# Two graph attentions: who makes the weighted rows and weighted one-hots of the last fifteen groups

## The chip, the core and the metric

The kernel runs on one core of a Trainium2 chip. The metric is the device time of one launch in microseconds (us), the median of several runs. TensorE (PE) multiplies matrices into PSUM, VectorE (DVE) and ScalarE (ACT) read SBUF and PSUM, GpSimd (POOL) works on SBUF and issues the indirect fetches, SyncE (SP) issues the other transfers. Each engine works through its own list of instructions in order and meets the others at semaphores.

## The reference

Four graph layers follow each other on 6250 nodes of 128 features and 106250 edges; the change touches the attentions of the second and third. The second has four heads:

```python
m = x_l[s] + x_r[d]
m = jnp.where(m >= 0, m, NEG_SLOPE * m)
e = jnp.einsum('ehc,hc->eh', m, att)
seg_max = jax.ops.segment_max(e, d, num_segments=N)
e = jnp.exp(e - seg_max[d])
denom = jax.ops.segment_sum(e, d, num_segments=N)
alpha = e / denom[d]
out = jax.ops.segment_sum(alpha[:, :, None] * x_l[s], d, num_segments=N)
```

The third has one head: `e = leaky_relu(a_src[src] + a_dst[dst], 0.2)`, the same softmax over the edges of a node, and `out = segment_sum(alpha[:, None] * h[src], dst)`.

## The kernel before

The edges are sorted by destination and cut into R = 126 groups of G = 7 tiles of P = 128 edges. `attend` (L1719 on) is called twice: attend1 with four heads (`two_sided`) and attend2 with one. Both are unrolled into 142 steps (`last_step`). A step g scores group g and sums group g - 15 (`LAG`), since the softmax weights of nine groups (a chunk, `CG`) are known only some steps after their scores. The table rows of the edges' other ends are fetched by GpSimd into a ring of 19 groups (`rows`).

Summing group g takes three engines. In attend1, ScalarE makes `hot` (one-hot of the destination, L1952 and L1955), VectorE makes `msg` (rows times weights, L2027, `message`), and TensorE multiplies the two (`sums`, L1872). In attend2, VectorE makes `hot` already weighted (seven instructions, L2017, `weighted_hot`), from differences that TensorE puts into PSUM (`fill_d`, L1838, fed by SP's `rel8`), and TensorE multiplies it with the fetched rows. VectorE then adds the seven products onto `acc` (`additions`, L2047): four after the first half of the multiplications, three after the second. Ahead of them it loads the seven node offsets from SBUF into its registers (L2033). The first half of a group's multiplications waits until the four additions of the group before are done, the second half for the last three.

On VectorE a step is: message or weighted hot of group g - 15, additions of group g - 16, in the first 126 steps also the mixing and scoring of group g, and in six steps of nine one piece of the softmax of a chunk (`local_max` L2055 on, `carry_max`, `whole_max`, `local_sum` L2107 on, `carry_sum`, `weights`). `weights` ends with the weights `p` (L2137); TensorE turns them into PSUM (`turn_alpha`, L1909); in attend1 VectorE reads them there, in attend2 ScalarE copies them into `alpha` in SBUF (`alpha_back`, L1969). Chunk 13, the last, is groups 117 to 125; its pieces fall into steps 126 to 131. From step 126 on no group is fetched, mixed or scored.

Of the kernel before, what the change touches and what calls it, by code (L numbers as in the profile page):

```python
# [17 lines left out]
P = 128  # L18
N = 6250
E = 106250  # L20
D = 128
NB = 50
NP = NB * P
G = 7
R = 126
# [5 lines left out]
CG = 9  # L31
# [6 lines left out]
CT = CG * G  # L38
RING = 19
LAG = 15  # L40
# [8 lines left out]
ALU = mybir.AluOpType  # L49
# [77 lines left out]
def landed(g, slots):  # L127

    return 16 * (G * (g // slots) + min(G, TD - g * G))
# [1591 lines left out]
def attend(nc, c, o, name, table, table_w, window, window_w, acc, heads, att):  # L1721
# [5 lines left out]
    two_sided = att is not None  # L1727
# [2 lines left out]
    nb = len(banks)  # L1730
    halves = ((0, 4), (4, G))
    last_step = R + LAG + 1

    with stage(nc, name) as st:
        rows = st.sb("rows", [P, RING, G, table_w])
# [4 lines left out]
        sc = st.sb("sc", [P, 2, CT * heads])  # L1740
        if two_sided:
            msg = st.sb("msg", [P, 2, G, D])
        else:
            alpha = st.sb("alpha", [P, 2, CT * heads])
        fl, low = st.sb("fl", [NR, 2, 4, P]), st.sb("low", [NR, 4, P])
        mf, mb, p = (st.sb(n, [NR, A, P]) for n in ("mf", "mb", "p"))
        edge, cr = st.sb("edge", [NR, 2, A]), st.sb("cr", [NR, 2, A])
# [7 lines left out]
        else:  # L1755
# [18 lines left out]
            st.sem(n) for n in ("turned", "edges_out", "edges_turned", "carries_out", "carries_turned", "factor_spread",  # L1774
                                "fade_ready", "exp_in", "exp_ready", "weighed", "alpha_turned", "alpha_ready"))

        by_head = lambda t, n: t[:, n].rearrange("p (a r) -> p a r", a=A)
        of_group = lambda t, g: t.rearrange("p (h t) -> p t h", h=heads)[:, (g % CG) * G:(g % CG + 1) * G, :]
        added_before = lambda g: 1 + g * G + (g + CG - 1) // CG

        def chunk_at(g, k):
            n, left = divmod(g - k, CG)
            return n - 1 if left == 0 and 1 <= n <= NCH else None

        with nc.Block() as block:
            @block.gpsimd
            def _(pool):
                for g in range(R):
# [5 lines left out]
                    for t in range(g * G, min(g * G + G, TD)):  # L1794
# [2 lines left out]
                            bass.IndirectOffsetOnAxis(ap=o.other[:, t:t + 1].bitcast(U32), axis=0)  # L1797
                        ).then_inc(fetched[g % RING], 16)

            @block.sync  # L1800
            def _(sp):
                for g in range(-1, last_step):
                    if g + 1 < R:
                        if g + 1 >= 2:
                            sp.wait_ge(squared_t, g)
                        sp.dma_start(rel_all[:, (g + 1) % 2, :], spread_row(o.rel_flat[g + 1], W)
                                     ).then_inc(rel_in[(g + 1) % 2], 16)
                    if 0 <= g < R:
                        _, base = nc.values_load_multi_w_load_instructions(
                            o.base[0:1, g * 8:g * 8 + 8], engines=[sp.engine], min_val=0, max_val=N,  # L1810
                            skip_runtime_bounds_check_because="keys are node numbers")
                        if g >= 3:
                            sp.wait_ge(expanded, nb * (g - 2))
                        with nc.allow_non_contiguous_dma(reason="a row of one value per node"):
                            for j in range(G):
                                sp.dma_start(win[:, g % 3, j, :], window[bass.ds(base[j], P), :]).then_inc(win_in[g % 3], 16)
                    d = g - LAG + 1
                    if not two_sided and 0 <= d < R:
                        if d >= 3:
                            sp.wait_ge(filled, d - 2)  # L1820
                        sp.dma_start(rel8[:, d % 3, :], o.rel_rows[d]).then_inc(rel8_in[d % 3], 16)
                    n = chunk_at(g + 1, 0)
                    if n is not None:
                        if n >= 2:
                            sp.wait_ge(weighed, n - 1)
                        for b in range(B):
                            sp.dma_start(fl[b * CT:(b + 1) * CT, n % 2].rearrange("r f e -> r (f e)"),
                                         o.flags[n * CT:(n + 1) * CT].rearrange("t f e -> t (f e)")
                                         ).then_inc(flags_in[n % 2], 16)

            @block.tensor
            def _(pe):
# [27 lines left out]
                        mm.then_inc(expanded, 1)  # L1860

                def sums(g):
                    pe.wait_ge(hot_ready, g + 1)
                    if two_sided:
                        pe.wait_ge(msg_ready, g + 1)
                    else:
                        pe.wait_ge(fetched[g % RING], landed(g, RING))
                    for j0, j1 in halves:
                        pe.wait_ge(added, added_before(g) - (G - j1 if g else 0))
                        for j in range(j0, j1):  # L1870
                            what = msg[:, g % 2, j, :] if two_sided else rows[:, g % RING, j, 0:D]
                            mm = pe.matmul(ps_sum[:, j, :], what, hot[:, g % 2, j, :], start=True, stop=True)  # L1872
                        mm.then_inc(summed, 1)
# [38 lines left out]
                for g in range(last_step):  # L1912
                    k0, k1, k2, k3, k4, k5 = (chunk_at(g, k) for k in range(6))
                    if g < R:
                        expand(g)
                    if k0 is not None:
                        turn_scores(k0)
                    if k1 is not None:
                        turn_edges(k1, 0)
                    if k2 is not None:  # L1920
                        turn_carries(k2, 0)
                    if not two_sided and 0 <= g - LAG + 1 < R:
                        fill_d(g - LAG + 1)
                    if 0 <= g - LAG < R:
                        sums(g - LAG)
                    if k3 is not None:
                        turn_edges(k3, 1)
                    if k4 is not None:
                        turn_carries(k4, 1)
                        spread_factor()  # L1930
                    if k5 is not None:
                        turn_alpha(k5)

            @block.scalar
            def _(act):
# [28 lines left out]

                def alpha_back(n):
                    act.wait_ge(alpha_turned, n + 1)
                    if n >= 2:
                        act.wait_ge(hot_ready, (n - 1) * CG)
                    act.copy(alpha[:, n % 2], ps_alpha(n)).then_inc(alpha_ready, 1)  # L1969

                one_hot_t(0)
                for g in range(last_step):
                    if chunk_at(g, 3) is not None:
                        exponents(chunk_at(g, 3))
                    if not two_sided and chunk_at(g, 6) is not None:
                        alpha_back(chunk_at(g, 6))
                    if g + 1 < R:
                        one_hot_t(g + 1)
                    if two_sided and 0 <= g - LAG + 1 < R:
                        one_hot(g - LAG + 1)  # L1980

            @block.vector
            def _(dve):
# [35 lines left out]

                def message(g):  # L2020
                    dve.wait_ge(alpha_turned, g // CG + 1)
                    dve.wait_ge(fetched[g % RING], landed(g, RING))
                    if g >= 2:
                        dve.wait_ge(summed, 2 * (g - 1))
# [119 lines left out]
                for g in range(last_step):  # L2144
                    k0, k1, k2, k3, k4, k5 = (chunk_at(g, k) for k in range(6))
                    adds = additions(g - LAG - 1)
                    if 0 <= g - LAG < R:
                        (message if two_sided else weighted_hot)(g - LAG)
                    next(adds, None)
                    if g < R:  # L2150
# [705 lines left out]
```

## Time and profile before

| | |
|---|---|
| median of 3 runs | 8643.58 us (8639.19 to 8659.22) |
| span of the profiled execution | 11206.2 us |
| PE, DVE, ACT, POOL busy in it | 52%, 47%, 19%, 54% |
| attend1 ends, attend2 ends (us in the span) | 6885, 8496 |

The profiled execution is longer than the timed ones. Where engines wait for transfers in the main loops, the profile shows waits of some ten microseconds. The shares are means over stages with different limits, so the stretch that is changed is read by itself.

### The profile page before, as it was taken

Reading aid. Unit: us, or ns where it says so; the run is one execution under the profiler, and the core shown is the slowest. Engines: PE = TensorE matmul, PEld = TensorE weight load, DVE = VectorE, ACT = ScalarE, POOL = GpSimd, SP = SyncE. Lnnn points to the kernel's source line nnn. Section 1 sums busy time; section 2 is a strip of 40 time slices with the busy share of each in tenths; the row PEclk is TensorE's granted clock in tenths of the full one; section 3 lists DMA queues with packets and bytes.
Section 4 is the critical chain, followed back from the end, with each engine's and each line's share of the span. In section 5 each row is a group of like instructions: output and inputs, shape, how many; then the busy total and the mean of one; then the engine's idle time right before and its main releaser. Section 6 shows DMA issues by size and latency. Waiting matters only on the chain. (4 is left out here: it accounts for less than half of the span.)

```text
span 11206.2 us, 124019 instructions
## 1 busy us (share of the span) xinstructions
PE 5773.8 (52%) x32444; PEld 5100.8 (46%) x32444; DVE 5220.5 (47%) x16881; ACT 2132.6 (19%) x4701; POOL 6057.7 (54%) x6231
## 2 busy tenths in 40 slices
PE   6555555777761266652555554365663333333333
PEld 5444444776661255542554544355552333333333
DVE  7545554444454266662555555244444333333334
ACT  1111111111111255541333344111111000000000
POOL 2555554555557544444444442555552666656664
PEclk8555556777775566666777776555555556565556
DMA  1000003565541133333333333233321222221111
GB/s 32 9 9 8 9 3 107 173 176 172 171 141 31 47 101 103 106 86 95 91 94 89 95 92 45 56 64 64 65 60 31 46 46 47 47 50 46 46 46 46
DMA packets 994448, 797.39 MB, mean 71 GB/s; under 512 B 425298, under 2 KB 867712, under 8 KB 993760
## 3 DMA queue, kind: packets, MB, share of 16 engines
q1 hardware_dynamic: 538308, 378.36, 13.0%
q0 software_dynamic: 211104, 354.07, 12.8%
q10 hardware_dynamic: 244600, 60.13, 2.4%
q8 instruction: 153, 2.51, 0.1%
q14 instruction: 283, 2.32, 0.1%
HBM read 696.34 MB, written 95.58 MB: 71 GB/s over the span
## 5 line engine op out<-in xcount | busy, mean ns | idle before, releaser
L1677 PE MATMUL conv_ps_sum<-conv_hot,conv_rows 128*128 128x128 f32 x3528 | 755.0, 390 | 1605.1 <-DVE conv_hot L1611 1002.8
L1677 PEld LDWEIGHTS conv_ps_sum<-conv_hot,conv_rows 128*128 128x128 f32 x3528 | 691.6, 293 | 1666.9 <-DVE conv_hot L1611 1080.3
L582 POOL DMA_INDIRECT payload_src<-load_src_pay,load_src_at_i x879 | 897.3, 1021 | 855.9 <-DVE load_src_at_i L546 601.9
L1795 POOL DMA_INDIRECT attend_rows<-xl_table,dst_other x879 | 829.8, 944 | 891.8 <-DVE attend_msg L2027 609.2
L1139 POOL DMA_INDIRECT scores_rows<-kv_table,scores_idx x882 | 843.7, 957 | 701.1 <-DVE scores_prod L1249 313.2
L1795 POOL DMA_INDIRECT attend_rows<-h_table,dst_other x879 | 830.1, 944 | 633.6 <-PE attend_ps_sum L1872 243.1
L1582 POOL DMA_INDIRECT conv_rows<-x_table,dst_other x879 | 836.8, 952 | 603.5 <-issue 247.8
L1582 POOL DMA_INDIRECT conv_rows<-conv_table,dst_other x879 | 837.1, 952 | 467.6 <-issue 247.5
L1624 DVE TENSOR_TENSOR acc<-acc,conv_ps_sum 128x128 f32 x1008 | 291.2, 289 | 1695.0 <-DMA attend_rows<-h_table,dst_other 822.6
L1855 PE MATMUL attend_ps_x<-attend_win,attend_hot_t 128*128 128x136 f32 (+1 forms) x3528 | 759.6, 322 | 421.1 <-issue 210.9
L713 POOL DMA_INDIRECT payload_dst<-place_dst_pay,place_dst_at_i x585 | 569.4, 973 | 577.5 <-DVE place_dst_at_i L857 394.1
L1855 PEld LDWEIGHTS attend_ps_x<-attend_win,attend_hot_t 128*128 128x128 f32 x3528 | 677.0, 264 | 427.0 <-issue 408.0
L1872 PE MATMUL attend_ps_sum<-attend_hot,attend_rows 128*128 128x128 f32 x1764 | 412.4, 424 | 438.9 <-DVE acc L2047 329.9
L2047 DVE TENSOR_TENSOR acc<-acc,attend_ps_sum 128x128 f32 x1764 | 504.2, 286 | 258.6 <-remote 92.2
L1872 PEld LDWEIGHTS attend_ps_sum<-attend_hot,attend_rows 128*128 128x128 f32 x1764 | 378.3, 324 | 522.4 <-issue 521.7
L1872 PE MATMUL attend_ps_sum<-attend_hot,attend_msg 128*128 128x128 f32 x1764 | 339.6, 358 | 522.0 <-DVE acc L2047 465.2
L1872 PEld LDWEIGHTS attend_ps_sum<-attend_hot,attend_msg 128*128 128x128 f32 x1764 | 301.4, 260 | 567.7 <-issue 532.0
L1190 PE MATMUL scores_ps_len<-const_ident,scores_length 128*128 128x128 f32 x1764 | 396.5, 413 | 289.3 <-ACT scores_hidden L1118 169.7
L1992 DVE SCALAR_TENSOR_TENSOR attend_mix<-attend_ps_x,att_wide 128x408 f32<-128x408 f32 x378 | 181.4, 484 | 740.6 <-DMA spill<-scores_rows 582.3
L1941 ACT ACTIVATE attend_hot_t<-attend_rel_all,const_minus_lane 128x896 f32<-128x896 bf16 x252 | 261.6, 1038 | 1321.8 <-DMA spill<-scores_rows 965.1
L1190 PEld LDWEIGHTS scores_ps_len<-const_ident,scores_length 128*128 128x128 f32 x1764 | 368.3, 316 | 307.9 <-issue 307.9
L771 PE MATMUL place_dst_ps_look<-place_dst_tab,place_dst_lo_t 128*128 128x50 f32 x1176 | 247.9, 394 | 457.5 <-issue 319.0
(469 smaller groups left out, 14765.2 us busy)
## 6 DMA issues: line engine op xcount, KB each, us to landing
attend_win<-xr_table SPq DMA_DIRECT2D x882, 68.0 KB
scores_win<-q_table ACTq DMA_DIRECT2D x882, 64.0 KB
spill<-scores_rows SPq DMA_DIRECT2D x126, 448.0 KB
place_dst_rows<-spill SPq DMA_DIRECT2D x126, 448.0 KB
attend_rel_all<-rel_flat_dst SPq DMA_DIRECT2D x252, 224.0 KB
place_dst_key_all<-key_rows_dst SPq DMA_DIRECT2D x84, 448.0 KB
x_nodes<-early_keys SPq DMA_DIRECT2D x42, 448.0 KB
place_dst_low_all<-low_rows_dst SPq DMA_DIRECT2D x84, 224.0 KB
```

The source lines that it names most:

```text
L582: pool.indirect_dma_start(o.payload, bass.IndirectOffsetOnAxis(ap=at_i[:, t:t + 1].bitcast(U32), axis=0), pay[:, t, :], None).then_inc(sca ...
L713: pool.indirect_dma_start(o.payload, bass.IndirectOffsetOnAxis(ap=at_i[:, t:t + 1].bitcast(U32), axis=0), pay[:, t, :], None).then_inc(sca ...
L1139: pool.indirect_dma_start(rows[:, s, j, :], None, table, bass.IndirectOffsetOnAxis(ap=idx[:, s, j:j + 1].bitcast(U32), axis=0)).then_inc(g ...
L1190: mm = pe.matmul(ps_len[:, j, :], length[:, s, j:j + 1].to_broadcast([P, P]), c.ident[:], start=True, stop=True)
L1582: pool.indirect_dma_start(rows[:, g % deep, t % G, :], None, table, bass.IndirectOffsetOnAxis(ap=o.other[:, t:t + 1].bitcast(U32), axis=0) ...
L1624: dve.tensor_tensor(at, at, ps_sum[:, n, j, :], ALU.add).then_inc(added, 1)
L1677: mm = pe.matmul(ps_sum[:, g % near, j, :], rows[:, g % deep, j, :], hot[:, g % near, j, :], start=True, stop=True)
L1795: pool.indirect_dma_start(rows[:, g % RING, t % G, :], None, table, bass.IndirectOffsetOnAxis(ap=o.other[:, t:t + 1].bitcast(U32), axis=0) ...
L1855: mm = pe.matmul(ps_x[:, bank, at:at + window_w], hot_t[:, g % 2, j, :], win[:, g % 3, j, :], start=True, stop=not two_sided)
L1872: mm = pe.matmul(ps_sum[:, j, :], what, hot[:, g % 2, j, :], start=True, stop=True)
L1941: act.activation(out, rel_all[:, g % 2, :].rearrange("p (j e) -> p j e", e=P), ACT.Square, bias=c.minus_lane[:, 0:1]).then_inc(squared_t, 1)
L2047: dve.tensor_tensor(at, at, ps_sum[:, j, :], ALU.add).then_inc(added, 1)
```

## The change

In both attentions GpSimd makes the product for groups 111 to 125 (`tail = R - LAG`), after its last fetch in its own list. In attend1 it reads rows and weights from SBUF, so ScalarE now copies the weights of chunks 12 and 13 out of PSUM there too, and VectorE's three own messages of chunk 12 (108 to 110) wait for that copy. In attend2 GpSimd compares the column numbers with the edge's offset and multiplies by the weight, seven instructions a group; TensorE's `fill_d` and SP's `rel8` loads of these groups fall away. TensorE's sums wait for `tail_ready` instead.

```diff
+    tail = R - LAG
+    tail_chunk = tail // CG
-        else:
-            alpha = st.sb("alpha", [P, 2, CT * heads])
+        alpha = st.sb("alpha", [P, 2, CT * heads])
...
+                def tail_message(g):
+                    pool.wait_ge(alpha_ready, g // CG - tail_chunk + 1)
+                    pool.wait_ge(fetched[g % RING], landed(g, RING))
+                    pool.wait_ge(summed, 2 * (g - 1))
+                    r = rows[:, g % RING, :, 0:heads * C].rearrange("p g (h d) -> p g h d", h=heads)[:, :, :, 0:D // heads]
+                    w = of_group(alpha[:, (g // CG) % 2], g).rearrange("p g (h o) -> p g h o", o=1).to_broadcast(
+                        [P, G, heads, D // heads])
+                    pool.tensor_tensor(msg[:, g % 2].rearrange("p g (h d) -> p g h d", h=heads), r, w,
+                                       ALU.mult).then_inc(tail_ready, 1)
+
+                def tail_hot(g):
+                    pool.wait_ge(alpha_ready, g // CG + 1)
+                    pool.wait_ge(summed, 2 * (g - 1))
+                    w = of_group(alpha[:, (g // CG) % 2], g)
+                    for j in range(G):
+                        t = g * G + j
+                        ins = pool.tensor_scalar(hot[:, g % 2, j, :], c.column[:], o.rel[:, t:t + 1], w[:, j, :],
+                                                 ALU.is_equal, ALU.mult)
+                    ins.then_inc(tail_ready, 1)
+
+                for g in range(tail, R):
+                    (tail_message if two_sided else tail_hot)(g)
...
-                    if not two_sided and 0 <= d < R:
+                    if not two_sided and 0 <= d < tail:
...
-                    if not two_sided and 0 <= g - LAG + 1 < R:
+                    if not two_sided and 0 <= g - LAG + 1 < tail:
                         fill_d(g - LAG + 1)
...
+                    if g >= tail:
+                        pe.wait_ge(tail_ready, g - tail + 1)
+                    elif two_sided:
                         pe.wait_ge(msg_ready, g + 1)
...
-                    if not two_sided and chunk_at(g, 6) is not None:
+                    if chunk_at(g, 6) is not None and (not two_sided or chunk_at(g, 6) >= tail_chunk):
                         alpha_back(chunk_at(g, 6))
...
                 def message(g):
                     dve.wait_ge(alpha_turned, g // CG + 1)
+                    if g // CG >= tail_chunk:
+                        dve.wait_ge(alpha_ready, g // CG - tail_chunk + 1)
...
-                    if 0 <= g - LAG < R:
+                    if 0 <= g - LAG < tail:
                         (message if two_sided else weighted_hot)(g - LAG)
```

## Rows read from the trace of the kernel before

**Rows 1.** The page's head: span of the profiled execution.

```profile
span 11206.2 us, 124019 instructions
```

**Rows 2.** By stretch: length, busy us (instructions) of PE, PEld, DVE, ACT, POOL; PEclk.

```profile
6802.87:6846.66 43.79, 24.07 (x103) 20.59 (x102) 35.11 (x104) 22.20 (x58) 0.00 (x0) 0.52 0.00 1
6846.66:6885.60 38.94, 24.07 (x126) 21.15 (x126) 29.01 (x80) 22.83 (x57) 0.00 (x0) 0.75 0.00 1
8408.65:8450.89 42.24, 26.95 (x119) 21.31 (x118) 33.99 (x130) 0.72 (x3) 0.00 (x0) 0.71 0.00 1
8450.89:8496.50 45.61, 32.75 (x142) 25.36 (x142) 36.01 (x134) 0.00 (x0) 0.00 (x0) 0.66 0.01 1
```

**Rows 3.** Timeline, attend1's last steps: start, length, engine, line, [idle before, releaser].

```profile
6846.66 1.09 DVE L2027 TENSOR_TENSOR attend_msg<-attend_rows,attend_ps_alpha 128x896 f32<-128x896 f32 x1 [0.78 <-PE attend_ps_alpha L1909]
...
6851.75 1.55 DVE L2047 TENSOR_TENSOR acc<-acc,attend_ps_sum 128x128 f32 x4
...
6871.13 1.55 DVE L2047 TENSOR_TENSOR acc<-acc,attend_ps_sum 128x128 f32 x4
6872.82 3.33 PE L1872 MATMUL attend_ps_sum<-attend_hot,attend_msg 128*128 128x128 f32 x14 [0.55 <-DVE acc L2047]
6873.92 1.08 DVE L2027 TENSOR_TENSOR attend_msg<-attend_rows,attend_ps_alpha 128x896 f32<-128x896 f32 x1
6876.18 2.15 ACT L1952 ACTIVATE attend_hot<-const_column,dst_rel 128x128 f32<-128x128 f32 x7 [0.65 <-PE attend_ps_sum L1872]
6878.37 1.04 ACT L1955 ACTIVATE attend_hot<-attend_hot,const_ones 128x896 f32<-128x896 f32 x1
6878.79 1.54 DVE L2047 TENSOR_TENSOR acc<-acc,attend_ps_sum 128x128 f32 x4
6882.20 1.55 DVE L2047 TENSOR_TENSOR acc<-acc,attend_ps_sum 128x128 f32 x4 [0.54 <-DVE acc L2047]
```

**Rows 4.** Line 2033, the register load ahead of the additions: ns min/median/max.

```profile
L2033 DVEq TENSOR_LOAD <-dst_base x252: 593/596/613, 5335.3 to 8492.8; - x126
```

**Rows 5.** Timeline, attend2's last steps.

```profile
8450.65 0.21 ACT L1969 COPY attend_alpha<-attend_ps_s 128x63 f32<-128x63 f32 x1 [21.25 <-PE attend_ps_s L1909]
...
8457.60 1.55 DVE L2047 TENSOR_TENSOR acc<-acc,attend_ps_sum 128x128 f32 x4
...
8490.17 1.54 DVE L2047 TENSOR_TENSOR acc<-acc,attend_ps_sum 128x128 f32 x4
8493.58 1.55 DVE L2047 TENSOR_TENSOR acc<-acc,attend_ps_sum 128x128 f32 x4 [0.54 <-DVE acc L2047]
```

**Rows 6.** Groups of GpSimd's instructions in the whole span: count, busy us, mean ns.

```profile
L2593 POOL TENSOR_TENSOR update_xb<-x_nodes,bias 128x640 f32<-128x640 f32 x10 | 15.3, 1537 | 140.2 <-POOLq L82 119.9 <-DVE update_y L2642 20.3
L2256 POOL TENSOR_TENSOR softmax_e<-softmax_e,acc 126x896 f32<-126x896 f32 x7 | 14.3, 2095 | 0.0
...
L234 POOL TENSOR_SCALAR_AFFINE_SELECT const_before<-const_ones 128x128 f32<-128x128 f32 x1 | 0.3, 293 | 0.1
```

**Rows 7.** An earlier stage, both engines at work: timeline; then all of line 2627.

```profile
4948.70 1.53 POOL L2598 TENSOR_TENSOR update_h<-update_h,ln_g 128x640 f32<-128x640 f32 x1
4948.86 1.40 DVE L2627 TENSOR_SCALAR update_ve<-update_mv 128x5 f32<-128x5 f32 x1
4950.31 1.54 POOL L2600 TENSOR_TENSOR update_h<-update_h,ln_b 128x640 f32<-128x640 f32 x1
4950.52 0.82 DVE L2642 TENSOR_TENSOR update_y<-update_ps_y,update_xb 128x640 f32<-128x640 f32 x1
...
L2627 DVE TENSOR_SCALAR update_ve<-update_mv x40: 169/171/1400, 4925.5 to 8559.7; 128x5 f32<-128x5 f32 x40
```

**Rows 8.** Timeline, attend1's `local_sum` step: sums of group 114, then a VectorE piece.

```profile
6826.47 3.33 PE L1872 MATMUL attend_ps_sum<-attend_hot,attend_msg 128*128 128x128 f32 x14 [2.87 <-DVE acc L2047]
...
6830.10 0.42 DVE L2112 TENSOR_TENSOR attend_mf<-attend_mf,attend_mb 126x256 f32<-126x256 f32 x1
```

More of the change, by code:

```diff
@@ L1775, in attend @@
                                 "fade_ready", "exp_in", "exp_ready", "weighed", "alpha_turned", "alpha_ready"))
+        tail_ready = st.sem("tail_ready")
         by_head = lambda t, n: t[:, n].rearrange("p (a r) -> p a r", a=A)
@@ L1862, in sums @@
                 def sums(g):
-                    pe.wait_ge(hot_ready, g + 1)
-                    if two_sided:
+                    if two_sided or g < tail:
+                        pe.wait_ge(hot_ready, g + 1)
+                    if g >= tail:
+                        pe.wait_ge(tail_ready, g - tail + 1)
+                    elif two_sided:
                         pe.wait_ge(msg_ready, g + 1)
-                    else:
+                    if not two_sided:
                         pe.wait_ge(fetched[g % RING], landed(g, RING))
@@ L1966, in alpha_back @@
                     act.wait_ge(alpha_turned, n + 1)
-                    if n >= 2:
+                    if not two_sided and n >= 2:
                         act.wait_ge(hot_ready, (n - 1) * CG)
```

## The prediction

> **What bounds the kernel now.** The change reaches only the end of each attention, so I read three views in this order: the busy times by stretch, to see who is full there; the timeline of the clean steps at the very end, for the length of a step and what ends each wait; then the rows of GpSimd, for the price of what moves to it. The span is 11206.2 us [rows 1] and the median of the runs 8643.58 us; the two differ by waits for transfers in the main loops. In the last steps of both attentions hardly a transfer runs and GpSimd does nothing at all [rows 2], so I take a microsecond there as a microsecond of the timed runs, make the sum against 11206.2 and carry the difference over.
>
> VectorE is busy 34 to 36 of 42 to 46 us in three of the four stretches and 29 of 39 in the other [rows 2], and what is left is short gaps between its linked instructions. In attend1 the clean steps go message, four additions, three additions, without a pause longer than 0.2 us. From the first addition of group 117 (6851.75) to that of 124 (6878.79) it takes 27.04 us, 3.86 for each of 7 groups [rows 3]. In attend2 the same groups take 8490.17 - 8457.60 = 32.57 us, 4.65 each [rows 5]. There VectorE is the bound.
>
> The rows also hold a step without message or hot: the last one. From group 124's additions to 125's it takes 6882.20 - 6878.79 = 3.41 us, and 8493.58 - 8490.17 = 3.41 in attend2. Both end a gap of 0.54 us in front of the additions [rows 3, 5]. That gap is the register load, 0.596 us on VectorE's own queue [rows 4], which otherwise passes under the message. So taking the 1.08 us message away brings the load into the open, and a step loses 3.86 - 3.41 = 0.45 us in attend1 and 4.65 - 3.41 = 1.24 in attend2, not the whole of what moved.
>
> **What is late next.** TensorE's first half waits for the four additions of the group before, and the next four additions wait for that half. Additions ending at 6872.68 let the multiplications start at 6872.82. These 14 passes take 3.33 us at the low clock, so the first half (8 of them) takes 1.90 [rows 3]. The chain is 1.55 + 0.14 + 1.90 + 0.10 for the semaphore (my estimate, under the 0.14 seen the other way) = 3.69 us. At the high clock the register load decides, with 3.41. The granted clock is 0.75 in attend1's last stretch, half way between the two levels, and 0.66 in attend2's, a third of the way [rows 2]. ScalarE's one-hot in attend1 takes 6879.41 - 6876.18 = 3.23 us [rows 3], below both.
>
> **The price on GpSimd.** A two-input product of 896 columns takes 2.10 us and one of 640 takes 1.54, hence 2.18 ns a column and 0.145 us fixed [rows 6]. The message has 896 columns, so I take 2.10 us; that its operands are strided and repeated is not in those rows, but at anything under 3.4 us it stays behind VectorE and costs nothing. The weighted one-hot has no row. Below, the one-input instruction of 128 columns stands at 0.29 us; above, two operations each priced like a product, 0.145 + 2 x 128 x 2.18 ns = 0.70. I take 0.42, a product of 128 columns (0.145 + 0.28), the middle kind: seven make 2.94 us a group, under 3.41.
>
> **Softmax steps (126 to 131), six in each attention.** Sums of the next group run beside the softmax piece, so only VectorE counts: 0.5 us less in attend1 (1.08 - 0.60), 1.22 in attend2 (seven hots at the step difference above), together 3.0 and 7.3 us.
>
> **Against it: the two engines block each other.** While GpSimd multiplies from 4948.70 to 4950.23, a VectorE tensor_scalar that has a median of 0.171 us takes 1.40 and ends at 4950.26, with GpSimd; an addition of a PSUM and an SBUF tensor right after it takes its 0.82 us beside GpSimd unhindered [rows 7]. The Trainium skill, page "SBUF — State Buffer", section "Who interferes with whom", has the same as a rule: the two engines share one port pair as an exclusive lock, held for a whole instruction, and a VectorE instruction with two SBUF inputs or in a 2-port mode needs it, one with a single SBUF input outside those modes doesn't. The trace agrees (1.40 against 0.82).
>
> Here the additions and the mixing have one input in PSUM and are free of it. The softmax pieces are not: scans of flags and weights, sums of forward and backward parts. GpSimd starts group g's message when the sums of group g - 2 end, which is in the middle of such a piece: sums of 114 end at 6829.80, and at 6830.10 VectorE adds two SBUF tensors [rows 8]. With a message from 6829.9 to 6832.0 in the way it would wait 1.9 us. Of six pieces the last two are free, since GpSimd's next group needs the last chunk's weights. Of the other four I count 2.2 hit at 1.9 us: 4.2 us in attend1, between 0 and 4 x 2.1 = 8.4. In attend2 the instructions are short and let go after 0.42; I take 1.5 us, between 0 and 4 x 2.
>
> **Hand-over to chunk 13.** In attend1 the message of 117 begins at 6846.66, when the weights are in PSUM, and its additions at 6851.75 [rows 3]. After: a copy by ScalarE (0.21 us for 63 columns [rows 5], 252 here; 0.2 to 0.84, I take 0.42), GpSimd 2.10, the first half 0.14 + 1.90 + 0.10, two hops of 0.1: additions at 6851.5, 0.2 earlier, at the high clock 1.1; I take 0.6. In attend2 the weights are copied by 8450.86; seven one-hots to 8453.8, then 2.14 and a hop: additions at 8456.0 instead of 8457.60 [rows 5], 1.6 us earlier.
>
> **Clean steps, seven intervals.** Attend1: 27.04 less 7 x 3.69 to 7 x 3.41 is 1.2 to 3.2; half way by its clock, 2.2. Attend2: 32.57 less the same is 6.7 to 8.7; a third of the way, 7.4.
>
> **Small.** Messages 108 to 110 wait for the copy too: 0 to 0.5 us, since transfers and the mixing bound those steps; I take 0.2. `fill_d`, the `rel8` loads and ScalarE's `alpha_back` ahead of its next one-hot lie beside other work: nothing. GpSimd has no fetch left to delay in these stretches [rows 2].
>
> **Sum.** Attend1: 3.0 + 0.6 + 2.2 - 4.2 - 0.2 = 1.4 us. Attend2: 7.3 + 1.6 + 7.4 - 1.5 = 14.8. Together 16.2 us: the profiled span 11190.0, the median 8643.6 - 16.2 = 8627.4 us. Nearly all of it is attend2.
>
> **The rivals.**
>
> (A) The engines hardly block each other and TensorE is granted the high clock: attend1 3.0 + 1.1 + 3.2 = 7.3, attend2 at 0.29 us a one-hot 7.3 + 3.4 + 8.7 = 19.4, 26.7 in all, 8617 us. For it: at the low clock two of the four pieces in attend2 are over before the sums end. Against it: rows 7 show the block in full length. The Trainium skill, page "GPSIMD Engine Reference", section 4.1, calls one-input work on GpSimd roughly line-rate, which would be an estimate on this side; no row has a one-hot on GpSimd.
>
> (B) GpSimd becomes attend2's bound. At 0.70 us a one-hot a group takes 4.9, the nine from 117 on end at 8450.9 + 44.1 = 8495.0, and additions of 125 come at 8497.1 instead of 8493.58: 3.5 us lost where I count 9.0 gained. With the blocking at its worst (8.4 and 4) attend1 gives 3.0 + 0.2 + 1.2 - 8.4 - 0.5 = -4.5 and attend2 7.3 - 3.5 - 4 = -0.2: 8648 us. With the middle blocking it is 1.4 + 7.3 - 3.5 - 1.5 = 3.7 gained, 8640.
>
> (C) Slower: the same place with a worse price. The nine groups cost 63 one-hots; the kernel loses 17.3 us from about 1.03 us each on (8450.9 + 64.9 + 2.1 is 24.4 past 8493.5, against 1.4 + 5.8 gained elsewhere). At 1.2 us it would be 8450.9 + 75.6 + 2.1, 35 late, 28 lost: 8671 us. For it: two scalars that change per partition have no row on GpSimd. Against: its 128-column row is 0.29.
>
> (D) It doesn't do what it says: GpSimd's fetches run into step 126, and its products come late. GpSimd shows no busy time from 6802.87 and from 8408.65 on [rows 2], so this would need the timed runs to differ; then the time stays at 8643.
>
> **How the numbers follow.** Forecast 0.50 (8622 to 8633), A 0.27 (8614 to 8624), B 0.15 (8633 to 8650), C 0.06, D 0.02. This kernel's measurement tells about 0.2% from no change, 17.3 us, so the line lies at 8626.3 and cuts the forecast: 0.18 of its 0.50 fall below. Faster 0.18 + 0.27 = 0.45; slower 0.06 and a little for runs that scatter, 0.08; the same 0.47. The range goes from A's 8616 to B's worst, 8648.
>
> **What would show it.** Right: no message and no L2017 of groups 111 on under VectorE, one-hots of 0.3 to 0.5 us under GpSimd, gaps of 0.5 us in front of the additions in the clean steps, which take 3.4 to 3.7 us in both attentions, and single softmax instructions in attend1 drawn out to 2 us. Wrong: one-hots above 0.5 us with additions waiting for TensorE and that for GpSimd (B, C); softmax pieces as long as before (A); attend1 gaining as much as attend2.

## The result, and the profile after

| | us, median (lowest to highest) | ratio to before, 95% interval |
|---|---|---|
| before, 16 runs | 8643.16 (8638.70 to 8659.22) | |
| after, 16 runs | 8659.77 (8655.12 to 8666.45) | 1.0018 (1.0011 to 1.0024) |

The change costs 16.6 us where I forecast 16.2 gained. The span of the profiled execution is 8659.9 us; that of the kernel before was 11206.2 [rows 1], so below the stages of before are taken from two later profiles of the same code (spans 8659.6 and 8645.0).

First the price. All instructions of the two new lines in the profile of after (ns min/median/max, from when to when):

```profile
L1819 POOL TENSOR_SCALAR attend_hot<-const_column,dst_rel,attend_alpha x105: 780/791/992, 6232.4 to 6320.6; 128x128 f32<-128x128 f32 x105
...
L1810 POOL TENSOR_TENSOR attend_msg<-attend_rows,attend_alpha x15: 1738/1742/1751, 4975.6 to 5053.7; 128x896 f32<-128x896 f32 x15
```

A one-hot takes 0.79 us, seven of them 5.4. The message takes 1.74, less than the 2.10 of [rows 6].

Stretches like those of [rows 2] (columns as there; in attend1 they begin earlier). Two lie in attend1, two in attend2:

```profile
4957.00:5016.00 59.00, 36.25 (x221) 32.54 (x220) 47.08 (x126) 30.09 (x71) 21.62 (x18) 0.75 0.12 29
5016.00:5065.40 49.40, 29.95 (x152) 26.34 (x150) 27.39 (x93) 29.03 (x73) 15.65 (x9) 0.74 0.00 1
6230.40:6274.10 43.70, 26.54 (x135) 23.56 (x134) 28.48 (x108) 0.72 (x3) 35.66 (x45) 0.66 0.02 4
6274.10:6331.40 57.30, 26.50 (x126) 24.03 (x126) 19.48 (x68) 0.00 (x0) 47.27 (x62) 0.62 0.00 0
```

In the last stretch VectorE's 36 busy us [rows 2] have become 19.5, and GpSimd is busy for 47.3 of 57.3. The load has moved and the bound has moved with it. The timeline of after shows the steps, for attend2 as in [rows 5]:

```profile
6272.32 0.21 ACT L1998 COPY attend_alpha<-attend_ps_s 128x63 f32<-128x63 f32 x1 [18.38 <-PE attend_ps_s L1938]
6272.64 48.73 POOL L1819 TENSOR_SCALAR attend_hot<-const_column,dst_rel,attend_alpha 128x128 f32<-128x128 f32 x63 [6.73 <-ACT attend_alpha L1998]
...
6280.23 1.55 DVE L2078 TENSOR_TENSOR acc<-acc,attend_ps_sum 128x128 f32 x4 [3.91 <-PE attend_ps_sum L1901]
...
6283.53 3.28 PE L1901 MATMUL attend_ps_sum<-attend_hot,attend_rows 128*128 128x128 f32 x14 [2.06 <-POOL attend_hot L1819]
6285.74 1.55 DVE L2078 TENSOR_TENSOR acc<-acc,attend_ps_sum 128x128 f32 x4 [2.63 <-PE attend_ps_sum L1901]
...
6321.42 3.36 PE L1901 MATMUL attend_ps_sum<-attend_hot,attend_rows 128*128 128x128 f32 x14 [3.22 <-POOL attend_hot L1819]
6323.64 1.55 DVE L2078 TENSOR_TENSOR acc<-acc,attend_ps_sum 128x128 f32 x4 [3.46 <-PE attend_ps_sum L1901]
6325.38 1.13 DVE L2078 TENSOR_TENSOR acc<-acc,attend_ps_sum 128x128 f32 x3 [0.20 <-DVE acc L2078]
6331.41 3.48 DVE L2394 TENSOR_SCALAR acc<-acc,bias 128x6250 f32<-128x6250 f32 x1 [4.89 <-PEq L82]
```

GpSimd runs the 63 one-hots of the last nine groups in a row without a pause (48.73 us), TensorE waits for it and VectorE for TensorE. VectorE is no brake on them: it is idle for two thirds of that stretch, and the shortest one-hot still takes 0.78 us. From the additions of 117 to those of 125 it takes 43.41 us (6280.23 to 6323.64), where before took 32.57 + 3.41 [rows 5]. And between the last addition and the next stage there are 4.89 us, 1.3 in the kernel before.

For attend1 as in [rows 3], a step at either clock, and VectorE's pieces beside GpSimd's messages:

```profile
4985.81 1.74 POOL L1810 TENSOR_TENSOR attend_msg<-attend_rows,attend_alpha 128x896 f32<-128x896 f32 x1 [3.06 <-PE attend_ps_sum L1901]
...
4986.49 1.08 DVE L2094 COPY attend_edge<-attend_mf 126x2 f32<-126x2 f32 x1
...
4994.89 1.59 DVE L2121 COPY attend_run_max<-attend_state 2x2 f32<-2x2 f32 x1
...
5007.94 1.61 DVE L2140 COPY attend_edge<-attend_mf 126x2 f32<-126x2 f32 x1
...
5033.98 1.55 DVE L2078 TENSOR_TENSOR acc<-acc,attend_ps_sum 128x128 f32 x4 [1.00 <-PE attend_ps_sum L1901]
...
5035.68 2.17 PE L1901 MATMUL attend_ps_sum<-attend_hot,attend_msg 128*128 128x128 f32 x14 [1.07 <-DVE acc L2078]
...
5037.40 1.55 DVE L2078 TENSOR_TENSOR acc<-acc,attend_ps_sum 128x128 f32 x4 [0.55 <-DVE acc L2078]
...
5048.47 1.55 DVE L2078 TENSOR_TENSOR acc<-acc,attend_ps_sum 128x128 f32 x4 [1.00 <-PE attend_ps_sum L1901]
...
5050.17 3.33 PE L1901 MATMUL attend_ps_sum<-attend_hot,attend_msg 128*128 128x128 f32 x14 [0.55 <-DVE acc L2078]
...
5052.35 1.55 DVE L2078 TENSOR_TENSOR acc<-acc,attend_ps_sum 128x128 f32 x4 [1.00 <-PE attend_ps_sum L1901]
```

At the high clock (14 passes in 2.17 us) a step is 3.42 us and ends with the register load's gap of 0.55; at the low clock (3.33 us) it is 3.88, no better than the 3.86 of [rows 3], because TensorE's first half comes 2.18 us after its start. Three copies of two columns take 1.1 to 1.6 us instead of 0.16 or 0.17; each lies beside a message that GpSimd began at 4985.81, 4994.71 and 5007.78.

### The profile page after: what moved, and what is told of

Its sections match the earlier page's. It is cut to its first block and busy times, and to the rows that moved or that the text cites. A ratio compares the mean times of both kernels' runs of the same rounds, so it can differ in the third digit from the quotient of the medians.

```text
span 8659.9 us, 123930 instructions
## 1 busy us (share of the span) xinstructions
PE 5418.0 (63%) x32414; PEld 4834.3 (56%) x32414; DVE 5190.3 (60%) x16761; ACT 2126.9 (25%) x4703; POOL 6172.0 (71%) x6351
## 5 line engine op out<-in xcount | busy, mean ns | idle before, releaser
L1677 PE MATMUL conv_ps_sum<-conv_hot,conv_rows 128*128 128x128 f32 x3528 | 825.0, 425 | 1248.9 <-issue 1182.3
L1677 PEld LDWEIGHTS conv_ps_sum<-conv_hot,conv_rows 128*128 128x128 f32 x3528 | 760.9, 326 | 1312.4 <-issue 1257.0
L460 PE MATMUL load_src_ps_look<-load_src_running,load_src_one_lo_t 128*128 128x50 f32 x1764 | 435.0, 349 | 0.0
L1884 PE MATMUL attend_ps_x<-attend_rows,const_ident 128*128 128x136 f32 x1764 | 414.8, 323 | 0.0
L460 PEld LDWEIGHTS load_src_ps_look<-load_src_running,load_src_one_lo_t 128*128 128x128 f32 x1764 | 390.7, 274 | 0.0
L1190 PE MATMUL scores_ps_len<-const_ident,scores_length 128*128 128x128 f32 x1764 | 318.3, 352 | 90.1 <-ACT scores_hidden L1118 88.5
L502 ACT COPY load_src_running<-load_src_ps_run 128x50 f32<-128x50 f32 x882 | 176.7, 200 | 785.7 <-PE load_src_ps_run L453 781.4
```

Of the source, the lines that this page charges most:

```text
L460: pe.matmul(ps_look[:, j, 0:HB], one_lo_t[:, s, j, :], running[:, k, :], start=True, stop=True).then_inc(looked, 1)
L1677: mm = pe.matmul(ps_sum[:, g % near, j, :], rows[:, g % deep, j, :], hot[:, g % near, j, :], start=True, stop=True)
L1884: mm = pe.matmul(ps_x[:, bank, at:at + window_w], c.ident[:], rows[:, g % RING, j, :], start=False, stop=True)
```

## The experiments

**Which attention?** `only_attend1` and `only_attend2` keep the change in one of the two: `tail = R` in the other. `before_again` is the kernel before.

> The kernel before once more, for a profile whose span is near the timed runs (the first one's was 11206 us). All theories: a span of 8640 to 8660 us and clean steps as before, 3.8 to 3.9 us in attend1 and 4.6 to 4.7 in attend2. Theory 3 (the loss lies outside the two tails, in code that only moved) expects the tails of this profile to last as long as those of the changed kernel, 82 us from group 110's additions on in attend1 and 90 in attend2; theories 1 and 2 expect some 82 and 86 or less.

> GpSimd makes the products of attend1 alone; attend2 as before. Theory 1 (GpSimd's one-hot of 0.79 us makes attend2's tail its own, 5.6 us a group): attend1 neither gains nor loses, since in the changed kernel's trace the steps take 3.42 us at the high clock, 3.88 at the low one, and three softmax instructions are drawn out by 0.9, 1.4 and 1.4 us: 8640 to 8646 us. Theory 2 (the blocking between GpSimd and VectorE is the loss): most of the 16 us are here, 8651 or more. Theory 3: about half of the loss, wherever the products are.

> GpSimd makes the weighted one-hots of attend2 alone; attend1 as before. Theory 1: all of the loss, 8656 to 8663 us. Theory 2: under 8650. Theory 3: about half.

`before_again` gave 8661.35 us in one run, level with the highest of before's 27 runs on that chip (8635.90 to 8661.31, median 8640.29). `only_attend1` gave 8638.80 us, ratio 0.9997 (0.9988 to 1.0006), `only_attend2` 8661.69, 1.0022 (1.0013 to 1.0031). So attend2 makes the loss. But by the profiles attend2 is only 1201.9 us long in `only_attend2` and 1197.9 in after, against 1195.6 in `before_again`: 2 to 6 us of more than 16.

**Is it the one-hot or GpSimd?** `rows_both` gives attend2's tail the form of attend1's: ScalarE makes plain one-hots, GpSimd one product of rows and weights a group.

```diff
-                    (tail_message if two_sided else tail_hot)(g)
+                    tail_message(g)
...
-                            what = msg[:, g % 2, j, :] if two_sided else rows[:, g % RING, j, 0:D]
+                            what = msg[:, g % 2, j, :] if two_sided or g >= tail else rows[:, g % RING, j, 0:D]
```

> Attend2's tail made as attend1's: ScalarE makes plain one-hots, GpSimd one product of rows and weights a group (1.74 us in place of seven times 0.79), TensorE multiplies the two. Theory 1: attend2's clean steps fall to 3.4 to 3.9 us, under the 4.65 of before, and the kernel comes out 5 to 10 us under the kernel before: 8633 to 8639. Theory 2: the product blocks VectorE's softmax pieces by 1.4 us each, so attend2 gains less than 3 us. Theory 3: as slow as the changed kernel.

8624.60 us, 0.9982 (0.9973 to 0.9991): 15.7 us faster than before, and 35 below the 8659.77 of the change, though that was taken on another chip. In its timeline GpSimd needs 1.69 us a group, and the clean steps of attend2 are those I had forecast for the change itself:

```profile
6268.98 1.55 DVE L2069 TENSOR_TENSOR acc<-acc,attend_ps_sum 128x128 f32 x4 [0.55 <-DVE acc L2069]
6269.47 2.15 ACT L1972 ACTIVATE attend_hot<-const_column,dst_rel 128x128 f32<-128x128 f32 x7
6269.60 1.69 POOL L1809 TENSOR_TENSOR attend_msg<-attend_rows,attend_alpha 128x896 f32<-128x896 f32 x1 [1.54 <-PE attend_ps_sum L1892]
...
6272.40 1.55 DVE L2069 TENSOR_TENSOR acc<-acc,attend_ps_sum 128x128 f32 x4 [0.54 <-DVE acc L2069]
```

Here a step takes 3.42 us, and from the additions of 117 to those of 125 it takes 28.6 us. By the profiles attend2 lasts 1178.4 us, against 1195.6 and 1192.5 in the kernel before. The idea was right and the division of the work was wrong.

**Where is the rest of the 16 us?** Three kernels on another chip (before there 8638.02, 8630.81 to 8644.52): the change once more, the kernel before profiled once more, and `hots_beside`, the whole kernel before to which GpSimd's 105 one-hots are added, into a tile of their own.

```diff
+                if not two_sided:
+                    for g in range(R - LAG, R):
...
+                            ins = pool.tensor_scalar(hot2[:, g % 2, j, :], c.column[:], o.rel[:, t:t + 1], w[:, j, :],
+                                                     ALU.is_equal, ALU.mult)
```

> The kernel before, whole, and in attend2 GpSimd makes the 105 weighted one-hots of groups 111 to 125 as in the change, but into a tile of their own that nobody reads; VectorE still makes the ones that are used. It costs an instruction on GpSimd with nobody waiting for it, and asks whether the instructions alone lengthen the run. Theory 1 (the loss is GpSimd's price in attend2's chain, 0.79 us a one-hot, and nothing else): nobody waits, so 8640 us, within 6, attend2 1195 to 1199 us long. Theory 2 (GpSimd's one-hots hold up VectorE's own instructions): attend2 longer than 1200 by the profile, VectorE's seven hots and scans drawn out, 8650 or more. Theory 3 (a program that holds these GpSimd instructions runs its earlier stages slower, by some 14 us, wherever nobody waits for them): attend2 as in theory 1, but 8650 to 8660, with the stretch up to attend1 near 3868 us. All: one-hots of 0.75 to 0.83 us.

> The changed kernel once more, with a profile of its own. By the profiles so far its attend2 is 2 us longer than that of the kernel before and its attend1 2 us shorter, so theory 1 (the rest of the 16.6 us is an accident of the one load of the program, or of the one profile) has it come back at 8640 to 8650 us here. Theory 3 (the earlier stages are slower in this program, every time) has it at 8655 to 8665, with the stretch up to attend1 at 3865 to 3872 us.

> The kernel before, profiled as the last of four on the chip, where the earlier profile of it was the first and 20 us above its median. If the first launch on a chip is what was slow, 8636 to 8648 us here, and the stretch up to attend1 near 3847 us instead of 3867, the rest as it was (1197, 68, 1196 and 2332 us). If each first launch of a program is slow, 8655 to 8665 again.

`after_again` repeats the loss: 8656.65 us, 1.0021 (1.0012 to 1.0030). `before_last` gave 8646.72 in one run. `hots_beside`, where nobody reads GpSimd's tiles, is the slowest: 8666.45, 1.0032 (1.0021 to 1.0044). Its timeline at attend2's end shows why, and it isn't VectorE's instructions:

```profile
6266.60 5.60 POOL L1811 TENSOR_SCALAR attend_hot<-const_column,dst_rel,attend_alpha 128x128 f32<-128x128 f32 x7 [1.63 <-issue]
...
6271.86 0.28 DVE L2127 TENSOR_TENSOR attend_mf<-attend_mf,attend_mb 63x128 f32<-63x128 f32 x1
...
6287.50 48.73 POOL L1811 TENSOR_SCALAR attend_hot<-const_column,dst_rel,attend_alpha 128x128 f32<-128x128 f32 x63 [9.38 <-ACT attend_alpha L1984]
...
6324.92 1.90 DVE L2032 TENSOR_SCALAR attend_hot<-attend_ps_d,attend_alpha 128x128 f32<-128x128 f32 x7
...
6332.34 1.13 DVE L2062 TENSOR_TENSOR acc<-acc,attend_ps_sum 128x128 f32 x3 [0.20 <-DVE acc L2062]
6346.28 3.48 DVE L2378 TENSOR_SCALAR acc<-acc,bias 128x6250 f32<-128x6250 f32 x1 [12.81 <-PEq L82]
```

VectorE's seven hots take 1.90 us beside GpSimd, its addition of two SBUF tensors 0.28, its steps 4.59, each as without it: no blocking that counts (theory 2 falls). But the next stage starts 12.81 us after VectorE's last addition and 10.05 after GpSimd's last one-hot (6287.50 + 48.73 = 6336.23). In the profiles of after, `after_again`, `only_attend1`, `only_attend2`, `rows_both`, `hots_beside` and `price_split` there are eleven ends of an attention up to which GpSimd computes; in each this lag is 10.0 to 10.1 us, whatever it computed. Between the stages the program has only the end of the block, the clearing of semaphores and a barrier of all engines (L81, L82); what GpSimd does there for 10 us stays open. In after the lag reaches past VectorE's end by 4.9 - 1.3 = 3.6 us in attend2, and by 2.9 - 1.3 = 1.6 in attend1.

That explains 5 us. About 10 more lie far in front, in line 582, where GpSimd scatters payloads by 879 indirect transfers. All of its instructions, in four profiles: `before_last`, after, `rows_both` and `hots_beside`.

```profile
L582 POOL DMA_INDIRECT payload_src<-load_src_pay,load_src_at_i x879: 952/958/1584, 160.4 to 1316.7; - x176
```

```profile
L582 POOL DMA_INDIRECT payload_src<-load_src_pay,load_src_at_i x879: 963/969/1622, 160.1 to 1326.6; - x176
```

```profile
L582 POOL DMA_INDIRECT payload_src<-load_src_pay,load_src_at_i x879: 952/958/1583, 160.3 to 1314.4; - x176
```

```profile
L582 POOL DMA_INDIRECT payload_src<-load_src_pay,load_src_at_i x879: 963/969/1622, 160.1 to 1328.5; - x176
```

Each transfer takes 11 ns longer, 9.7 us for 879, in a stage that is bound by GpSimd's issue, and the stage ends 10 us later. The change touches nothing there. The like scatters of line 713 stay at 952/958 in all four. In `hots_beside` the lag (12.81 - 1.3) and this loop (12) make up 23 of the 28 us that it costs.

**What in the program slows line 582?** Kernels on a third chip (before 8650.52, 8639.47 to 8661.39). `one_hot_beside` is the kernel before with one GpSimd one-hot added, `many_products` with 105 GpSimd products of 128 columns in place of `hots_beside`'s, and `scalar_first` is the change with one tensor_scalar among the constants.

```diff
...
+                    pool.tensor_scalar(hot2[:, 0, 0, :], c.column[:], o.rel[:, 0:1], w[:, 0, :],
+                                       ALU.is_equal, ALU.mult).then_inc(beside, 1)
```

```diff
+                            ins = pool.tensor_tensor(hot2[:, g % 2, j, :], c.column[:], c.ones[:], ALU.mult)
```

```diff
+                pool.tensor_scalar(c.ones[:], c.ones[:], 1.0, 1.0, ALU.mult, ALU.mult).then_inc(ones_ready, 1)
+                pool.wait_ge(ones_ready, 2)
```

> The kernel before, whole, and in attend2 GpSimd makes one single weighted one-hot, after its last fetch, that nobody reads. Nothing in either attention can be lengthened by it. Theory A (the kind of instruction, anywhere in the program, makes the scatters of line 582 slower): median 969 ns, that stage ends at 1326 to 1329 us, and the kernel is 8646 to 8654 us, 10 us above the kernel before. Theory B (the number of instructions): 958 to 962 ns, the stage ends by 1321 us, 8634 to 8644 us.

> The kernel before, whole, and in attend2 GpSimd makes 105 two-input products of 128 columns (column numbers times ones) into a tile that nobody reads, where the run hots_beside had it make 105 weighted one-hots. Price: my forecast put the one-hot at 0.42 us as a product of 128 columns; if a product costs what I thought, 0.40 to 0.45 us here, if a small instruction has a larger fixed part, near 0.7 to 0.8. Theory A (the 11 ns more on each of the 879 scatters of line 582, 10 us in all, come from the kind of instruction: a GpSimd tensor_scalar anywhere in the program): the scatters stay at a median of 958 to 962 ns, the stage ends by 1321 us. Theory B (they come from the number of instructions added): 969 ns, 1326 us or later. The stage end: if attend2 waits for GpSimd's last instruction with 10 us behind it, as in hots_beside (12.83 us before the batch norm), products that end earlier cost it less: at 0.42 us they end over 20 us before VectorE and the gap is 1.3 us as in the kernel before. Theory A then gives 8636 to 8646 us, theory B 8648 to 8656. Two-input products may hold up VectorE's two-input instructions, some 2 to 5 us on top.

> The changed kernel, with one more GpSimd tensor_scalar at the very start (ones times 1 times 1, with the constants, before any scatter). Line 582 is GpSimd's first loop after the constants, and it alone is slower in the changed kernel (963/969 ns against 952/958), while the like scatters of line 713, later, are not. If the slow-down hangs on whether that kind of instruction has already run, the scatters return to 952/958 ns and the stage ends near 1317 us; if it hangs on its being in the program at all, 963/969 and 1326 us as before. One profile; the times of the tails stay as in the changed kernel: one-hots 0.79 us, attend2 1197 to 1200 us.

`one_hot_beside` costs 14.7 us (8665.23, 1.0017, 1.0008 to 1.0026) with a single instruction of 0.81 us that nobody waits for; `many_products` with 105 instructions costs nothing that can be told (8654.24, 1.0002, 0.9993 to 1.0011), although GpSimd's last product, which ends 10.04 us ahead of the next stage, holds it up by 1.2. Line 582 in the two, and line 584 (the same, two lines down) in `scalar_first`:

```profile
L582 POOL DMA_INDIRECT payload_src<-load_src_pay,load_src_at_i x879: 964/969/1627, 160.3 to 1327.1; - x176
```

```profile
L582 POOL DMA_INDIRECT payload_src<-load_src_pay,load_src_at_i x879: 952/958/1584, 160.4 to 1316.5; - x176
```

```profile
L584 POOL DMA_INDIRECT payload_src<-load_src_pay,load_src_at_i x879: 965/970/1673, 160.6 to 1328.0; - x176
```

So it is the kind of instruction, though it stands far behind the loop, and neither the number nor whether one has run already (`scalar_first`, one run of 8679.61 us). All 15 profiles divide so: a median of 969 to 972 ns in the eight with a GpSimd tensor_scalar, 958 to 962 in the seven without one. Why that kind, and why that loop alone, stays open. `many_products` also prices what I had put the one-hot at:

```profile
L1809 POOL TENSOR_TENSOR attend_hot<-const_column,const_ones x105: 448/453/498, 6235.9 to 6321.6; 128x128 f32<-128x128 f32 x105
```

A product of 128 columns is 0.453 us (I had 0.42 from [rows 6]); the one-hot just isn't one.

**What is dear in the one-hot?** `price_split` and `price_kinds` are the change with other instructions in its place. They leave out the offset, the weight or the comparison in some groups, so they don't compute the attention; only the durations are read. The edit of `price_split`:

```diff
-                                                 ALU.is_equal, ALU.mult)
+                            ins = pool.tensor_scalar(hot[:, g % 2, j, :], c.column[:], o.rel[:, t:t + 1], None,
+                                                     ALU.is_equal)
...
+                            ins = pool.tensor_scalar(hot[:, g % 2, j, :], c.column[:], 1.0, 0.5,
+                                                     ALU.is_equal, ALU.mult)
```

> The changed kernel with three kinds of the GpSimd one-hot in attend2: groups 111 to 115 with two scalars from SBUF (offset and weight) as before, 116 to 120 with the offset alone (no weight: left out), 121 to 125 with two constants in the instruction (neither offset nor weight: left out). It measures what in the 0.79 us is paid for what. If each scalar that is read per partition costs a fixed part: about 0.79, 0.54, 0.29 us. If it is the second operation that costs: 0.79, 0.4 to 0.5, 0.79. If it is the kind of instruction, whatever its scalars: 0.79 in all three. In the clean steps of attend2 the additions follow GpSimd where seven take over 3.4 us, and VectorE's register load where they take less.

> The changed kernel with four other kinds of the GpSimd instruction in attend2's one-hot (none of them is the one-hot: comparison, offset or weight are left out): groups 111 to 114 subtract and multiply with both scalars from SBUF, 115 to 118 subtract alone with the offset from SBUF, 119 to 122 compare alone with a constant, 123 to 125 subtract and multiply with two constants. Known: compare and multiply 0.79 us with two scalars from SBUF and 0.68 with two constants, compare alone with one from SBUF 0.62, multiply twice with constants 0.29. If the comparison is what is dear (0.68 - 0.29 = 0.39 us of it): about 0.40, 0.29 to 0.34, 0.55 to 0.62, 0.29. If the scalars from SBUF are: 0.6 to 0.8, 0.5 to 0.6, 0.29, 0.29. The scatters of line 582 stay at a median of 969 ns, since the kind of instruction is still in the program.

`price_split`, all of the three lines (both scalars from SBUF; one scalar, one operation; two constants):

```profile
L1820 POOL TENSOR_SCALAR attend_hot<-const_column,dst_rel,attend_alpha x35: 780/792/1004, 6229.1 to 6258.3; 128x128 f32<-128x128 f32 x35
...
L1823 POOL TENSOR_SCALAR attend_hot<-const_column,dst_rel x35: 592/617/635, 6259.0 to 6286.6; 128x128 f32<-128x128 f32 x35
...
L1826 POOL TENSOR_SCALAR attend_hot<-const_column x35: 677/680/685, 6287.2 to 6307.8; 128x128 f32<-128x128 f32 x35
```

`price_kinds` (subtract and multiply, both scalars from SBUF; subtract alone, one scalar; compare alone, a constant; subtract and multiply, two constants):

```profile
L1820 POOL TENSOR_SCALAR attend_hot<-const_column,dst_rel,attend_alpha x28: 781/787/1002, 6232.0 to 6255.1; 128x128 f32<-128x128 f32 x28
...
L1823 POOL TENSOR_SCALAR attend_hot<-const_column,dst_rel x28: 598/602/606, 6256.1 to 6281.2; 128x128 f32<-128x128 f32 x28
...
L1826 POOL TENSOR_SCALAR attend_hot<-const_column x28: 526/527/542, 6281.8 to 6295.1; 128x128 f32<-128x128 f32 x28
...
L1828 POOL TENSOR_SCALAR attend_hot<-const_column x21: 642/642/652, 6295.6 to 6307.7; 128x128 f32<-128x128 f32 x21
```

Neither expectation holds. Comparing costs hardly more than subtracting (0.792 and 0.787 with two scalars from SBUF, 0.680 and 0.642 with two constants). One operation with a constant is already 0.53 us, a second operation adds 0.15 (0.680 - 0.527), a scalar from SBUF 0.06 to 0.09 (0.680 to 0.792 for two; 0.527 to 0.617 for one). The dear part is the basis, and it alone is above a two-input product of the same size (0.453). Both kernels also have line 582 at a median of 969 ns. The one multiply-twice in `scalar_first` took 0.293; why that one is cheap I can't say.

**A last version.** `rows_short` is `rows_both` with GpSimd starting at group 117 in attend1 and VectorE making the rows of 125 in both.

```diff
-    tail = R - LAG
+    tail = (NCH - 1) * CG if two_sided else R - LAG
+    late = R - 1
...
-                for g in range(tail, R):
+                for g in range(tail, late):
```

> The best version so far (rows times weights on GpSimd in both attentions, plain one-hots on ScalarE, 8624.6 us) with two edits: in attend1 GpSimd starts only at group 117, with the last chunk, and in both attentions VectorE makes the rows of the last group, 125, itself. Blocking: GpSimd's products then no longer lie beside attend1's softmax pieces, so its COPY of one column is back at 0.14 to 0.17 us where it was 1.1 to 1.6, which returns some 4 us and gives up six shorter steps worth 3. Stage end: GpSimd ends 3.4 us earlier, so if 10 us after its last instruction the stage ends, the gap before the next stage falls from 2.7 (attend1) and 1.8 us (attend2) to 1.3, at a price of 0.45 us for VectorE's product. Together 1 to 2 us less than rows_both, 8620 to 8626 us, not to be told from it by time alone; the profile decides. If the gaps stay at 2.7 and 1.8, GpSimd is not what the stage end waits for.

8630.06 us, 0.9974 (0.9965 to 0.9983): 20.5 us under before on that chip, `rows_both` 15.7 on its own; the intervals overlap, so which is better stays open. The gaps at the stage ends fell from 2.7 and 1.8 us to 1.3 both, with GpSimd's last product 12.4 and 13.4 us ahead of the next stage: the lag is now covered. In its softmax pieces no instruction is drawn out. `rows_both` had two, beside messages begun at 4979.08 and 4992.87; in `rows_short` the same instructions take 0.16 and 0.42 us. The second is the addition of [rows 8]:

```profile
4979.14 1.70 DVE L2111 TENSOR_SCALAR attend_fade<-attend_fade 2x2 f32<-2x2 f32 x1
...
4993.01 1.88 DVE L2134 TENSOR_TENSOR attend_mf<-attend_mf,attend_mb 126x256 f32<-126x256 f32 x1
```

## Why the prediction was wrong

Stage by stage, forecast (gain positive) and measured; before is the mean of `before_again` and `before_last`, after that of the two profiles of the change; line 582 is read from the two on one chip, `before_last` and `after_again`. The mean spans, 8652.3 and 8657.0 us, differ by less than the medians, as the two profiled runs of before (8661.35 and 8646.72) lie above before's medians; so stages are compared and not spans.

| | forecast | measured |
|---|---|---|
| attend2 up to the last weights (softmax steps, blocking) | 7.3 - 1.5 = 5.8 | 1146.2 - 1138.7 = 7.5 |
| attend2, hand-over to 117 | 1.6 | 7.4 - 8.4 = -0.9 |
| attend2, additions of 117 to 125 | 7.4 | 36.2 - 43.4 = -7.2 |
| attend1 up to the last weights | 3.0 - 4.2 - 0.2 = -1.4 | 1154.7 - 1154.8 = -0.1 |
| attend1, hand-over | 0.6 | 5.9 - 5.0 = 0.8 |
| attend1, 117 to 125 | 2.2 | 30.4 - 28.9 = 1.5 |
| both stage ends | 0 | -3.6 - 1.5 = -5.1 |
| line 582 | 0 | about -10 |

- **The failed step is the price on GpSimd.** "I take 0.42, a product of 128 columns"; it is 0.79, above even my upper bound of 0.70. I had set the bounds from an affine select (0.29) and from products, and took the bound for "two operations each priced like a product", but a tensor_scalar isn't made of products: it was a kind without any row. The Trainium skill, page "GPSIMD Engine Reference", section 4.1, which I weighed as one-input work near line rate, differs from what the runs show at this size (one input with one constant 0.53 us, two inputs 0.45), and the measurement decides. At 0.79 us GpSimd bounds attend2, and the two lines above on attend2's groups 117 to 125, 9.0 gained by the forecast, lost 8.1. What follows was foreseen as rival B: 63 one-hots at 0.79 rather than 0.70 cost 5.7 us more than B's 3.7 gained, a loss of 2.0.
- **Two costs that no step had.** A GpSimd that computes to the end of a stage holds the next one for 10 us; two stage ends lost 5.1. In the kernel before GpSimd was done over 90 us earlier, and I counted "nothing" for it because I asked only whom its products feed. And the kind of instruction slows line 582 by 10 us. With these, B's 2.0 becomes 2.0 + 5.1 + 10 = 17. The measured column adds up to a loss of 13.5 of the 16.6 (18.6 in `after_again`); the other 3 to 5 us I can't place, since the untouched stages from line 582 to attend1 alone vary by 12 us between profiles (2539 to 2551). My slower rival (C) needed 1.03 us a one-hot for such a loss: its sign was right, but half of the loss came from costs that it did not have.
- **Right:** that VectorE is relieved up to the last weights; the register load that comes into the open (0.55 us, steps of 3.42 at the high clock); that the engines block each other in attend1 (three pieces, 0.91 + 1.43 + 1.44 = 3.8 us against 4.2 foreseen, from 0.17 and 0.16 each). That attend1 comes out at about nothing is in part luck: the stage end (-1.5) stands against a smaller loss up to the last weights (-0.1 for -1.4).
- **Mis-sized beside it:** the low-clock chain, 3.88 us where I had 3.69. The first half with its hand-over takes 2.18, not 1.90 + 0.10, so at that clock attend1's steps gain nothing. The blocking in attend2, 1.5 forecast, comes to some 0.7: beside one-hots no softmax instruction is more than 0.14 us longer. The rule of the Trainium skill (page "SBUF — State Buffer", section "Who interferes with whom") agrees for the two-input message (1.08 to 1.61 us in place of 0.16, 1.88 in place of 0.42); an addition of two SBUF tensors wholly beside a one-hot (6271.86 in `hots_beside`) would wait by it and took its 0.28 us, and there the measurement decides.

## What to carry to other kernels

Before moving work to an engine, find a row of that very instruction on that engine; where there is none, price it by the worst kind that does the same, and prefer a form that already has a row (one product of 896 columns, 1.7 us, beside ScalarE's plain one-hots, did the work of seven weighted ones, 5.4 us). Ask also what waits for the engine to finish, not only for its result: an idle engine that is given work until the end of a stage becomes part of that stage's end. And compare stages that the edit does not touch: a change of program can cost there.

## What was unexpected of the hardware

- GpSimd's last instruction in an attention is followed by at least 10.0 us before the next stage starts; shown where it is the latest engine (a gap of 12.81 us) and where an earlier end covers the lag (1.33).
- One GpSimd tensor_scalar in attend2 adds 11 ns to each indirect scatter of one early loop (958 to 969 ns) and 14.7 us (7 to 23 by the interval) to the kernel; 105 tensor_tensors don't slow the loop.
- A GpSimd tensor_scalar of 128x128 takes 0.53 to 0.79 us in attend2 (one that multiplies twice by constants took 0.29 at the start), a tensor_tensor 0.45.
